# A ViT block with routed experts: own step table for the last batches, transposed scores in four banks, early routing of eight tiles, shared powers

## The edit

The steps at which a batch's late work is done are looked up in a table `DUE`: the usual offset, and for the last batches single steps of their own. The transposed scores of the last batch alternate between `st_ps` and `s_ps`, from the step on which no more scores for maxima are made. Tiles 0 to 7 get their top two, ranks and one-hot rows in steps 57 to 66; the other nine are ranked after the loop, tiles 8 to 13 having had their top two at step 75. The row tiles' transposes read the normalised rows before gamma and beta, which are folded into the router's weights (`r_t`, `r_shift`) at setup; the scaling by gamma and beta stays for the rows that are gathered. The two norms in a row use one power each in place of one after the other. The class token's steps move likewise.

```diff
-GROUPS = ((0, 14), (14, 17))
+TOPS = ((0, 8), (8, 14), (14, 17))
+GROUPS = ((0, 8), (8, 17))
...
-        LAST = 8 * (B + 2) + 7
-        AT_TOP, AT_EXP, AT_RANK, AT_COUNT, AT_ROWS = (8 * B + n for n in (14, 15, 15, 15, 15))
+        LAST = 8 * (B + 2) + 1
+        DUE = {}
+
+        def plan(what, usual, *late):
+
+            for i in range(B):
+                DUE[what, late[i - B + len(late)] if i >= B - len(late) else usual + 8 * i] = i
+
+        plan("weigh0", 9, 66)
+        plan("weigh1", 11, 68)
+        plan("weigh2", 13, 70)
+        plan("weigh3", 15, 71)
+        plan("normal0", 10, 67)
+        plan("normal1", 13, 69)
+        plan("normal2", 15, 71)
+        plan("normal3", 16, 72)
+        plan("op", 20, 69, 73)
+        plan("add", 21, 70, 74)
+        plan("stats", 22, 71, 74)
+        plan("post", 22, 71, 74)
+        plan("u2", 24, 72, 75)
+        plan("base", 25, 74, 77)
+        plan("xnt", 26, 73, 76)
+        plan("xnt_copy", 27, 74, 76)
+        plan("scale", 27, 75, 77)
+        plan("lg", 27, 68, 75, 77)
+        plan("base_out", 26, 76, 78)
+        plan("xn_out", 28, 76, 78)
+        AT_TURN, AT_PV, AT_SEL, AT_OCC, AT_OP, AT_POST, AT_U2, AT_BASE, AT_CLG = 61, 67, 69, 70, 71, 72, 73, 74, 75
+        AT_TOP, AT_EXP, AT_PICK, AT_RANK, AT_COUNT, AT_ROWS, AT_TOP1 = 57, 58, 59, 61, 62, 65, 75
...
+        def st_of(n):
+
+            return s_ps if n > 8 * (B - 1) and n % 2 else st_ps
...
-                if i == B and s == 7:
+                if due("base_out", k) is not None:
+                    store_base(due("base_out", k))
+                if due("xn_out", k) is not None:
+                    store_xn(due("xn_out", k))
+                if k == 71:
                     sp.wait_ge(pv_done, 4 * B)
                     for e in range(E):
                         sp.dma_start(w1_sb[:, e, :, :], w1_v[:, e, :, :]).then_inc(w_late_in, 16)
...
-            def post_norm_(stats, t, p, n, ready):
+            def post_norm_(stats, t, p, n, ready, base):
 
                 mu, var = stats
-                r, v2, sx, nx, br, nb, nm = (t[0:p, m, 0:n] for m in range(7))
+                r, sx, nx, br, nb, nm = (t[0:p, m, 0:n] for m in (0, 2, 3, 4, 5, 6))
+                step.done(pool.tensor_scalar(sx, var, 1.0 + EPS, EPS * EPS, ALU.mult, ALU.add))
+                step.done(pool.tensor_tensor(out=sx, in0=sx, in1=mhalf[0:p, 0:n], op=ALU.pow))
+                step.done(pool.tensor_scalar(nm, mu, -1.0, None, ALU.mult))
+                pool.tensor_tensor(out=nx, in0=nm, in1=sx, op=ALU.mult).then_inc(ready, 1)
                 step.done(power(r, var))
-                step.done(pool.tensor_tensor(out=v2, in0=var, in1=r, op=ALU.mult))
-                step.done(pool.tensor_tensor(out=v2, in0=v2, in1=r, op=ALU.mult))
-                step.done(power(v2, v2))
-                step.done(pool.tensor_scalar(nm, mu, -1.0, None, ALU.mult))
-                step.done(pool.tensor_tensor(out=sx, in0=v2, in1=r, op=ALU.mult))
-                step.done(pool.tensor_tensor(out=nx, in0=nm, in1=sx, op=ALU.mult))
                 step.done(pool.tensor_tensor(out=nb, in0=nm, in1=r, op=ALU.mult))
-                pool.tensor_scalar(br, r, 1.0, None, ALU.add).then_inc(ready, 1)
+                pool.tensor_scalar(br, r, 1.0, None, ALU.add).then_inc(base, 1)
...
             def scale_xn(i):
-                pool.wait_ge(u2_ready, 2 * i + 2)
+                _, full, _, n = m_of("xnt", i)
+                pool.wait_ge(full, n + 1)
                 tile = xn[:, i % 2, :, :]
...
-                dve.tensor_copy(lgt[:, 2 * i:2 * i + 2, :], m[:, 0:2 * E].rearrange("p (t e) -> p t e", t=2)).then_inc(free, 1)
+                dve.tensor_tensor(out=lgt[:, 2 * i:2 * i + 2, :], in0=m[:, 0:2 * E].rearrange("p (t e) -> p t e", t=2),
+                                  in1=r_shift[:, :].unsqueeze(1).to_broadcast([P, 2, E]), op=ALU.add).then_inc(free, 1)
...
-            def rows_of(n):
+            def rows_of(n, picks=(0, 1)):
 
                 t0, t1 = GROUPS[n]
-                for k in range(2):
+                for k in picks:
                     dve.tensor_tensor(out=ohp[:, 17 * k + t0:17 * k + t1, :],
...
                 if k == AT_TOP:
-                    for b in range(GROUPS[0][1] // 2):
+                    dve.wait_ge(kr_ready, B)
+                    dve.wait_ge(h_ready, B + 1)
+                    taken(dve, "v", B - 1)
+                    for b in range(TOPS[0][1] // 2):
                         taken(dve, "lg", b)
-                    top_two(0)
+                    top_start(0)
+                if k == AT_PICK:
+                    top_share(0)
+                    top_pick(0, 0)
+                if k == AT_PICK + 1:
+                    top_pick(0, 1)
                 if k == AT_COUNT:
                     count(0)
+                if k == AT_COUNT + 1:
                     ranks(0)
-                if k == AT_ROWS:
-                    rows_of(0)
+                if AT_ROWS <= k < AT_ROWS + 2:
+                    rows_of(0, (k - AT_ROWS,))
+                if k == AT_TOP1:
+                    for b in range(TOPS[1][0] // 2, TOPS[1][1] // 2):
+                        taken(dve, "lg", b)
+                    top_start(1)
+                    top_share(1)
+                    top_pick(1, 0)
+                    top_pick(1, 1)
...
-            taken(dve, "c_lg")
-            for b in range(GROUPS[0][1] // 2, B):
-                taken(dve, "lg", b)
-            top_two(1)
+
+            taken(dve, "c_lg", 0)
+            taken(dve, "lg", B - 1)
+            top_start(2)
+            top_share(2)
+            top_pick(2, 0)
+            top_pick(2, 1)
             count(1)
...
-                    wait(pe, exp_done, nt)
+                    st = st_of(nt)
+                    if nt <= 8 * (B - 1) + 1:
+                        wait(pe, exp_done, nt)
+                    else:
+                        pe.wait_ge(exp_done, nt - 1)
+                    if nt == 8 * (B - 1) + 1:
+                        pe.wait_ge(s_max, 8 * B)
...
             def turn_xn(i):
                 m, full = use_bank("xnt", i)
-                pe.wait_ge(xn_ready, i + 1)
                 for t in range(2):
+                    pe.wait_ge(u2_ready, 2 * i + t + 1)
```

More of the change, by code:

```diff
@@ L376, in m_uses @@
                 uses += [("scls", i + 1), ("zt", i + 2)]
[L377 to L384, removed]
+            if k == AT_TURN:
+                uses += [("c_turn", 0), ("rank", 0)]
+            return [use for use in uses if use[1] is not None and has(use[1])]
         AHEAD = [("u", 0), ("u", 1), ("zt", 0), ("q", 0), ("k", 0), ("v", 0), ("zt", 1), ("scls", 0)]
@@ L800, in _ @@
                     copy_u(i + 2)
-                if s == 4 and has(i - 3):
-                    copy_xnt(i - 3)
+                if due("xnt_copy", k) is not None and k < 72:
+                    copy_xnt(due("xnt_copy", k))
+                if k == 64:
+                    make_u2(5)
                 if s == 7 and has(i + 1):
@@ L808, in _ @@
                     exp_router(0)
[L809 to L812, removed]
+                if due("u2", k) is not None and k < 64:
+                    make_u2(due("u2", k))
+                if due("base", k) is not None and k < 72:
+                    make_base(due("base", k))
                 if s == 2 and has(i - 1):
@@ L832, in _ @@
                 if i == B - 1 and s == 6:
-                    m, full, free, n = m_of("c_turn")
+                    m, full, free, n = m_of("c_turn", 0)
                     act.wait_ge(full, n + 1)
@@ L837, in _ @@
                                    ACT.Copy).then_inc(free, 1)
-                if i == B and s == 2:
-                    m, full, free, n = m_of("c_sel")
+                if k == AT_OCC:
+                    m, full, free, n = m_of("c_sel", 0)
                     act.wait_ge(full, n + 1)
                     act.activation(occ[:, :, :], m[:, 0:KC * B].rearrange("p (c b) -> p c b", c=KC), ACT.Copy).then_inc(free, 1)
-                if i == B and s == 6:
+                if k == 72:
+                    make_u2(B - 2)
+                if k == AT_U2:
                     act.wait_ge(c_post, 1)
@@ L845, in _ @@
                                    scale=rp[0:B, 2, 2, 0:1]).then_inc(cu2_ready, 1)
+                if k == AT_BASE:
+                    copy_xnt(B - 2)
+                    make_base(B - 2)
+                    act.wait_ge(c_base, 1)
                     act.activation(h1c[:, :], h1c[:, :], ACT.Identity, bias=rp[0:B, 2, 5, 0:1],
                                    scale=rp[0:B, 2, 4, 0:1]).then_inc(cbase_ready, 1)
-                if i == B + 1 and s == 1:
-                    m, full, free, n = m_of("c_xnt")
+                if k == AT_CLG:
+                    m, full, free, n = m_of("c_xnt", 0)
                     act.wait_ge(full, n + 1)
                     act.activation(xntc[:, :, :], m[:, 0:KC * B].rearrange("p (k b) -> p k b", k=KC), ACT.Copy).then_inc(free, 1)
```

(168 more changed lines are left out.)

210 lines of the change are left out of this document (87 added, 123 removed).

## The computation

```python
h = layernorm_no_shift(patchify(x) @ W) * tok_gamma
h = concat([cls_tok, h], axis=1)                        # 8 x 257 x 256
h = h + attention(layernorm(h))                         # 16 heads of 16, rotary, w_qkv, w_out, b_out
# feed-forward: res = layernorm(h), then
xn     = layernorm(res) * gamma + beta
probs  = softmax(xn @ router_w.T / 1.5)                 # 8 experts
w, idx = top_k(probs, 2)
out    = sum_over_top2(w * (silu(xn @ W1[e]) @ W2[e])) + res
h = h + out
```

## Where the time went without the edit

| | |
|---|---|
| time, median of 3 | 641.05 us (636.72 to 641.07) |
| profiled execution | 639.4 us, its span 637.6 us |
| granted TensorE clock, mean | 0.937 |
| busy share: PE, DVE, ACT, POOL | 88%, 48%, 33%, 46% |
| attention steps | about 52 to 285 us |
| end of attention to the expert stage | about 285 to 330 us |

### One profiled run, no edit

One profiled execution on the slowest core, in us unless ns is written; L12 is line 12 of the kernel. 1 busy time (PEld: TensorE's weight loads), 2 busy tenths in 40 slices (PEclk: granted clock), 3 DMA queues, 4 the chain that ended last, 5 costly groups with the idle time before them and its releaser, 6 DMA issues.

```text
span 637.6 us, 12915 instructions
## 1 busy us (share of the span) xinstructions
PE 562.4 (88%) x4601; PEld 459.2 (72%) x4602; DVE 307.6 (48%) x653; ACT 212.1 (33%) x344; POOL 290.7 (46%) x426
## 2 busy tenths in 40 slices
PE   2887999999999988874139999999999999999993
PEld 2765656666666655543138999999999999999992
DVE  7456487887877887345894222222222222222210
ACT  2522374665656655441102221122211222112220
POOL 3377362777585630354022444445444444444522
PEclk9978899999999998895559999999999999999998
DMA  8500000010010124509800221211222112222221
GB/s 230 173 2 2 3 2 3 3 36 20 18 37 3 37 86 150 165 21 412 301 18 26 34 41 33 41 33 33 41 33 41 33 33 41 33 41 33 33 25 17
DMA packets 27091, 37.72 MB, mean 59 GB/s; under 512 B 2712, under 2 KB 22960, under 8 KB 27056
## 3 DMA queue, kind: packets, MB, share of 16 engines
q1 hardware_dynamic: 18400, 25.24, 11.6%
q0 software_dynamic: 7680, 10.49, 10.0%
q10 hardware_dynamic: 976, 1.51, 0.8%
HBM read 27.38 MB, written 9.58 MB: 58 GB/s over the span
## 4 chain that ended last, share of the span: by engine, by line
PE 80%; DVE 10%; POOL 3%; issue 3%; ACT 2%; ACTq 1%; POOLq 0%; DVEq 0%
PE m_ps L1297 24%; PE s_ps L1297 21%; PE o_ps L1297 17%; PE st_ps L1297 13%; DVE mx L950 2%; PE o_ps L1616 1%; PE m_ps L1460 1%; ACTq L418 1%; DVE ohp L1102 1%; ACT xt L700 1%; PE m_ps L1408 1%; PE m_ps L1399 1%; DVE vals L1245 0%; DVE oq L980 0%; POOL turned L573 0%
## 5 line engine op out<-in xcount | busy, mean ns | idle before, releaser
L662 POOL DMA_INDIRECT out<-yb,s_idx x40 | 75.6, 1891 | 102.1 <-DVE yb L1259 100.7
L950 DVE TENSOR_REDUCE mx<-s_ps 128x4 f32<-128x1024 f32 x64 | 77.9, 1217 | 50.8 <-PE s_ps L1297 50.5
L755 ACT ACTIVATE pt<-st_ps 128x1024 f32<-128x1024 f32 x64 | 65.5, 1024 | 68.7 <-PE st_ps L1297 68.7
L1297 PE MATMUL s_ps<-kr,qm 32*128 32x256 f32 x512 | 75.6, 414 | 10.5 <-DVE mx L950 10.5
L1297 PE MATMUL st_ps<-qm,km 32*128 32x256 f32 x512 | 74.6, 409 | 1.9 <-ACT pt L755 1.9
L1297 PEld LDWEIGHTS st_ps<-xgt,w1c 128*128 128x128 f32 x640 | 74.5, 192 | 2.0 <-ACT xgt L859 1.0
L1297 PEld LDWEIGHTS s_ps<-xgt,w1c 128*128 128x128 f32 x640 | 74.5, 192 | 1.9 <-ACT xgt L859 0.9
L1297 PE MATMUL st_ps<-xgt,w1c 128*128 128x128 f32 x640 | 74.8, 275 | 0.7 <-ACT xgt L859 0.7
L1297 PE MATMUL s_ps<-xgt,w1c 128*128 128x128 f32 x640 | 74.8, 275 | 0.5 <-ACT xgt L859 0.5
L1297 PE MATMUL o_ps<-w_sb,ht 128*128 x320 | 72.4, 379 | 0.0
L1297 PE MATMUL m_ps<-w_sb,ht 128*128 x320 | 72.4, 379 | 0.0
(11 more groups left out here) (259 smaller groups left out, 808.7 us busy)
## 6 DMA issues: line engine op xcount, KB each, us to landing
w_sb<-w SPq DMA_DIRECT2D x16, 1024.0 KB, 8.1
out<-h SPq DMA_DIRECT2D x8, 256.0 KB, 3.3
xn_rows<-xn SPq DMA_DIRECT2D x8, 256.0 KB, 3.4
xin<-x SPq DMA_DIRECT2D x8, 128.0 KB, 4.4
xin<-x ACTq DMA_DIRECT2D x8, 128.0 KB, 5.3
wq_raw<-w_qkv SPq DMA_DIRECT2D x1, 768.0 KB, 6.7
xg<-xn_rows,g_idx POOLq DMA_INDIRECT x40, 2.8
out<-yb,s_idx POOLq DMA_INDIRECT x40, 4.0
```

The costliest lines, as they stand in the source:

```text
L662: pool.indirect_dma_start(out[:, :], bass.IndirectOffsetOnAxis(s_idx[:, par, :], 0), yb[:, par, :], None, compute_op=ALU.add).then_inc(y_a ...
L755: act.activation(pt[:, n % 4, :, :, :].rearrange("p r t q -> p (r t q)"), st_ps[:, :], ACT.Exp, scale=1.0 / HD ** 0.5).then_inc(exp_done, 1)
L950: dve.tensor_reduce(out=mx[:, i % 2, :, col0:col0 + 2], in_=s_ps[:, :].rearrange("p (r t k) -> p t r k", r=2, t=2), op=ALU.max, axis=AX.X) ...
L1297: return pe.matmul(out_, lhs, rhs, start=start, stop=stop)
```

## A guess before measuring

From the last batch's scores to the first expert tile a serial chain over all engines was taken to bound the kernel. Gains of 2 + 7 = 9 us from 641 gave 632 us, 625 to 639 in 8 of 10 cases.

## Timing with the edit

New time over old: 0.9855, so faster.

The changed kernel took 630.32 us (median of 4 runs, 628.51 to 634.40), the kernel before 640.81 us beside it. The ratio is 0.9855, with a 95% interval of 0.9816 to 0.9893. The profiled execution took 634.4 us, its span 632.4 us, at a mean granted clock of 0.942.

A forecast was written before the change was run, and what follows sets the result against it.

The forecast's parts named there:

- the last batch and its drain: From the last batch's scores to the end of weighing: 6 us gained, 4 us of added routing showing, net 2 us.
- the tail: After weighing, up to the first expert tile: 9 us less until the last logits, second group 2 us more, net 7 us.
- The norm chain: Last norm before the router: shared powers save about 2.6 us of 4.4, folding gamma and beta into the router 2.8 us.
- The drain: Last scores to weighing's end: four banks remove TensorE's waits for exp in seven steps, weighing ends perhaps 6 us earlier.
- The last batch: VectorE gets the routing of eight tiles here, about 11 us of small operations, of which 4 us show.
- The way to the other side: Last batch's steps stretch by the full 11 us, tail returns only 6 us: 646 us; slower by over 1%: 0.08.
- The floor: Late weights before the expert stage: loaded about 31 us after release, routing needs some 34 us, so nearly the limit.

## Review

### Why the prediction was right, and where its terms missed

The prediction was 632 us, from 2 us gained in the last batch and its drain and 7 us in the tail; 630.3 us was measured. The sum came out so near because its errors offset one another. In the traces, which together gain 10.0 us, the last batch and its drain gave 6.2 us instead of 2, the tail 5.9 instead of 7, and the expert stage, which was not in the sum, took 1.8 back (other stages 0.4).

**Main cause.** The gain rests on the shorter norm chain on GpSimd: with the old powers and the gamma and beta passes put back, and all else as changed, the kernel took 639.4 us for 630.3, and from batch 1 to the end 565.3 us in the trace, as before the change (565.2), for 555.2 changed. The passes alone put back cost 6.5 us, the old powers alone 4.5 us. That is their worth in the new order of steps, which puts the norms of batch 6, of the class token and of batch 7 in a row on GpSimd. What the shorter chain would bring in the old order, and what the new order brings or costs by itself, no run shows. The parts don't simply add up to the whole change either: one bank pair instead of two for the transposed scores cost 3.8 us on its own.

**The norm chain: the right work, but not on the path that was priced.** The prediction counted 2.6 us for the powers and 2.8 us for the passes on batch 7's own path. In the kernel before the end did not wait for that path: the last logits' product was done at 307.4 us, and its copy waited until 309.88 for the first group's table. The chain that ended last ran through GpSimd's work for the rows ahead of it (kernel before; start, duration, engine and line):

```profile
280.50 0.23 POOL rp L530
...
284.63 0.68 POOL xnc L640
...
285.38 0.71 POOL xnc L641
286.09 1.23 POOL xn L599
...
287.39 1.27 POOL xn L601
...
288.80 1.09 PE m_ps L1460 x4
289.89 3.43 PE m_ps L1297 x8
293.34 0.70 DVE h L990
```

These are the norm of batch 6, the class token's two passes and batch 6's two passes, the passes 4.0 us long, from 284.63 to 288.66; batch 6's transposes on TensorE and, next in its order, batch 7's output projection stood behind them. The projection ran at a granted clock of 0.50 (3.62 us); in the changed kernel it took 1.97 at 1.00. In the changed kernel the chain runs through the class token's norm and batch 7's norm, then ScalarE, whose exp for tiles 8 to 13 stands behind the copy of batch 7's transposed rows, and then the picks of these tiles. So the shared powers do lie on its path. With powers and passes both undone the class token's logits, behind which these picks stand in VectorE's queue, came 10.2 us later after the weights' release, and the first list of rows 7.8 us later.

**The tail: 7 us forecast, 5.9 measured** (weights' release to the first list, 42.9 to 36.9 us). Release to last logits shrank from 25.3 to 17.1 us, 8.2 of the 9 forecast, and the part behind them grew by 2.2, the 2 forecast. The 8.2 are made up otherwise than forecast: batch 7's output projection was done, and its rows ready to be added, 8.7 us after the release before and 3.7 after; VectorE's picks began 1.5 us later behind that; and from their start to the copy of the last logits it took 14.6 us with the ranks and the table of fourteen tiles, 9.9 with the picks of six. What kept it from more was not foreseen: the last logits' product was done at about 294.9 us and its copy waited until 300.6 for the picks of six tiles, four operations of which took 0.95, 0.64, 1.74 and 1.30 us instead of 0.21 under GpSimd's passes. Holding the passes back moved the stretching onto the next picks and gained nothing.

**The drain: right in direction and size, its explanation half right.** Forecast: 6 us less until the weighing ends, by bank waits removed in seven steps. Measured: 7.1 us less (29.4 to 22.4). The kernel before has only three bare waits for exp in that stretch (0.80, 1.12 and 1.12 us), the changed one has one (1.09), a difference of 2.0 us. The kernel before had lost more than waits there: its granted clock averaged 0.88, for 0.98 after, and behind its second wait the scores took 2.08 us and the weighing 1.94, for 1.13 and 1.07. With one pair of banks put back the stretch is 26.2 us, so the banks give 3.8 us, waits and clock together. The other 3.3 us belong to the rest of the change: the old norm chain put back lengthens this stretch by about 1 us, and the new order of steps was not taken back alone.

**The last batch: mis-sized.** The prediction let 4 us of the eight tiles' routing show; the batch grew by 0.9 us. Taken alone the routing costs 3.2 us (23.8 us with it, 20.5 without), near the 4; the rest of the change shortened the batch by 2.4 us (22.9 to 20.5), which was not in the sum. VectorE's work for it, 11 us in the forecast, was 8.8: with the routing early VectorE was busy 4.1 us more in the last batch and 4.7 more in the drain.

**What was not in the sum at all:** the expert stage grew by 1.8 us (301.5 to 303.3). Its first product took 6.00 us for 3.84; TensorE was granted half its clock (0.50) until about 333 us, 4 us into it. It grew with the routing of eight tiles: with that undone the stage took 301.4 us and the first product ran at 1.00. So the early routing, which the prediction booked as part of the tail's gain, takes 5.9 us out of the tail and gives it back, 3.2 us in the last batch and 1.9 us in the expert stage among it; with it undone the kernel took 631.97 us (ratio to before 0.9846, 0.9767 to 0.9925, for 0.9855 with it): no measurable difference.

**The way to the other side** (the score steps stretched by 11 us) did not come: 0.9 us. **The floor** by the late weights' load did not bind: its transfers ended near 315 us, the first copy of a W1 tile started at 326.1.

### What to carry to other kernels

In a serial end phase, look at what stands in the queue of the slowest small-operation engine, not only at the last item's own dependences: scaling that can be folded into a constant matrix and a power that need not wait for another were worth 10 us in this kernel's new order of steps, more than twice what the banks gave. Follow the chain that ended last before pricing a saving: in the kernel before, the last rows' own work was not on it. The routing moved out of the tail was paid for where it landed (3.2 us) and in the stage behind it (1.9 us); price both ends before counting such a move as a gain. When whole runs scatter by a stretch that the change does not touch, compare traces from a common event behind it.

### What the runs showed of the hardware

- VectorE's small operations with two tensor inputs in SBUF stop while GpSimd runs a pass over SBUF: four that take 0.21 us elsewhere took 0.64 to 1.74, and each ended 0.06 to 0.07 us behind the end of a pass (the longest at 297.66, the pass at 297.59). The longest stood through two passes without a gap between them, 0.71 and 1.25 us. Reductions, with one input, stayed at 0.20 us in the same stretch. Held back, the passes did the same to other operations (1.59 us for 0.18), and the first picks ran at 0.21 us while the weights loaded at 403 to 424 GB/s. The Trainium skill, "SBUF — State Buffer", section "SBUF: two separate sides", says that VectorE and GpSimd share a port pair under an exclusive lock, taken for a whole instruction, and names VectorE operations with two SBUF inputs, against GpSimd operations that read SBUF. The trace agrees: the two-input operations waited for a pass to end, the one-input reductions did not.
- In all six traced kernels with a second group of nine tiles the first W1 product took 5.5 to 6.1 us, in both with a group of three 3.84 us. In the changed kernel the granted clock was 0.50 until about 333 us, in the one with the routing put back until about 327, a microsecond before that product. What of the idle time ahead decides it was not tried.
- Batch 0, with almost the same code, took 27.8 to 32.1 us in the traces of the changed kernel and its variants, at a mean granted clock of 0.76 down to 0.65. That spread, 4.3 us, compares with 5.9 us between the changed kernel's runs (628.5 to 634.4 us); in the runs without a trace the stretch can't be seen.
